# Second attention: maxima six units ahead instead of four, and another order of SyncE's transfers

## The chip, the cores and the metric

The kernel runs on one core of a Trainium2 chip. The metric is the device time of one execution in microseconds, the median of several.

## The reference, cut to what matters

Four layers follow one another on 1024 tokens of width 512: multi-head latent attention, a gated feed-forward layer, a second attention without a mask, and a dequantised linear layer, each with a layer norm before and after it and a residual sum. The change is in the second attention. It has 32 heads of 16 columns:

```python
B, S, H = x.shape
hd = H // HEADS
scale = 1.0 / np.sqrt(hd)
qkv = x @ attn_qkvw + attn_qkvb
...
scores = jnp.einsum('bhqd,bhkd->bhqk', q, k) * scale
probs = jax.nn.softmax(scores, axis=-1)
ctx = jnp.einsum('bhqk,bhkd->bhqd', probs, v)
ctx = jnp.transpose(ctx, (0, 2, 1, 3)).reshape(B, S, H)
return ctx @ attn_ow + attn_ob
```

## The kernel before, in words

`mha_heads` does the scores, the softmax and the product with v; `mha_tail` after it projects, normalises and runs the linear layer. The heads are taken in 8 groups of 4 (`GROUPS`). A group's queries are split in two halves of 512, and a half in 8 blocks of 128 keys, so that a group has 16 **units** (half, key block) and the whole has 128.

Each score needs its row's maximum before the exponential, so the scores are made twice. First TensorE computes them with the queries on the partitions (`maximum`, line 1599: one matmul of 512 keys for 128 queries of one head into one of three PSUM banks, `ah_ring`), and VectorE takes the negated maximum of each (`take_one`, line 1684). There are 64 such maxima in a group (32 for a half, a *batch*) and 512 in all, four for each unit. When a batch is done, VectorE joins the two key halves (`join`, line 1693) and turns the result into rows (`turn`, line 1702); SyncE writes these rows by four small DMAs into an extra row of `q_stack` (`put_max`, line 1511), where the second product subtracts them by itself: `scores` (line 1614) computes key-by-query scores minus maximum, ScalarE takes the exponential of 1024 columns at a time (line 1667), and `mix` (line 1629) adds up probabilities times v for four heads side by side. Columns of ones in v yield the sums of the softmax.

TensorE's order is written out by hand: before unit 0 it computes `FIRST` = 36 maxima; in unit n come the scores of one pair of heads, some maxima, the scores of the other pair, one more, the mix of the unit before, and some more. How many are done by then is

```python
upto = min(FIRST + 7 * n, HALF_MAX + LEAD + PER_UNIT * n)
```

with `HALF_MAX` = 32, `LEAD` = 4 * 4 = 16 and `PER_UNIT` = 4: the first units have 7 maxima each, until 16 maxima are ahead of the batch that the next half needs, then 4 each. A maximum m waits until VectorE has taken number m-3 (three banks). TensorE, VectorE and SyncE each work strictly in the order written.

When a half is done, ScalarE copies its result out of PSUM (`take_out`, line 1662). Class `Shares` divides by the sums: `put` (lines 1404 and 1407) moves sums and context by one DMA and four more; `invert` (line 1417) is VectorE's reciprocal of the sums, placed in VectorE's order of maxima at m = 32 (b + 1) + `LEAD` + 52 for batch b, that is at unit 13 of a group for its first half and at unit 5 of the next for its second; `spread_inverse` (lines 1422 and 1426) writes the inverse to HBM, waits for it and reads it back spread over 64 partitions; `divide` (from line 1433) is GpSimd's.

SyncE issues every DMA of this stage, in one order. Per group g from 1: `spread_inverse(g-1, 0)`, `put(g-1, 1)`, the loads of group g+2 (`load`, lines 1496 and 1499: twelve of 128 KB and one of 512 KB; only for g up to 5), `put_max(g, 1)`, `spread_inverse(g-1, 1)`, for g up to 4 `load_weights(g-1)` (lines 1516 to 1520: four of 256 KB for the last layer), `put(g, 0)`, `put_max(g+1, 0)`.

Of the kernel before, what the change touches and what calls it, by code (L numbers as in the profile page):

```python
# [52 lines left out]
GROUPS = H // 4  # L53
# [6 lines left out]
def wait(engine, semaphore, value):  # L60

    if isinstance(value, int) and value <= 0:
        return
    engine.wait_ge(semaphore, value)
# [1378 lines left out]
def mha_heads(nc, io, scratch, later, shares):  # L1443

    with ExitStack() as ctx:
# [4 lines left out]
        NUNIT = NHALF * NT  # L1450
        UNITS = GROUPS * NUNIT
        HALF_MAX = 4 * NT
        NMAX = NHALF * HALF_MAX
        TOTAL = NMAX * GROUPS
        PER_UNIT = NMAX // NUNIT
        LEAD = 4 * PER_UNIT
        FIRST = HALF_MAX + 4
        STACK_DMAS = 12
        q_stack = [sb(f"q_stack{i}", [P, 2, S], F32R) for i in range(DEPTH)]
# [24 lines left out]
        v_rows = scratch["v"].rearrange("(t p) n -> p t n", p=P)  # L1484
        rows_01 = scratch["rows_01"].rearrange("n (h s) -> n h s", h=4)
        stack_rows = lambda p, count: slice(64 * p, 64 * p + count)

        @block.sync
        def _(sp):
            def load(g):  # L1490
                a = g % DEPTH
                wait(sp, scores_ready, 2 * NUNIT * (g - DEPTH + 1))
                for p in range(2):
                    for kind, stack, parts in ((0, q_stack[a], (0, 0, 1)), (1, k_stack[a], (0, 1, 0))):
                        for n, part in enumerate(parts):
                            sp.dma_start(stack[64 * p + n * HD:64 * p + (n + 1) * HD, :, :].bitcast(F32),
                                         qk_rows[part, kind, g, p]).then_inc(stacks_in[a], 16)
                wait(sp, mixed, NUNIT * (g - DEPTH + 1))
                sp.dma_start(v[a][:], v_rows[:, :, 4 * g * 2 * HD:4 * (g + 1) * 2 * HD]).then_inc(v_in[a], 16)

            def put_ones(a):
                for p in range(2):
                    row = 64 * p + PARTS
                    sp.dma_start(k_stack[a][row:row + 1, :, :].bitcast(F32), rows_01[1:2, 0:2]).then_inc(stacks_in[a], 16)

            def put_max(g, half):
                sp.wait_ge(rows_ready, NHALF * g + half + 1)
                for head in range(4):
                    p, c = divmod(head, 2)
                    row = 64 * p + PARTS  # L1510
                    sp.dma_start(q_stack[g % DEPTH][row:row + 1, c, half * BANK:(half + 1) * BANK].bitcast(F32),
                                 rows[half][4 * head:4 * head + 4, :]).then_inc(rows_in[half], 16)

            def load_weights(k):
                wait(sp, weights_used, k)
                sp.dma_start(raw[:], io["o_w"][:, k, :]).then_inc(weights_in, 16)
                sp.dma_start(codes[:], io["qweight"][k * P:(k + 1) * P, :]).then_inc(weights_in, 16)
                for dst, src in ((zeros, io["zeros"]), (scales, io["scales"])):
                    rows = src[k * P // QGROUP:(k + 1) * P // QGROUP, :].unsqueeze(1)
                    sp.dma_start(dst[:], rows.to_broadcast([P // QGROUP, QGROUP, D])).then_inc(weights_in, 16)  # L1520

            def put_bias():
                sp.wait_ge(bias_split, 2)
                for n, part in enumerate((bias_hi, bias_lo)):
                    sp.dma_start(later["bias"][n:n + 1, :, :].bitcast(F32), part[:]).then_inc(bias_in, 16)

            for g in range(2):
                put_ones(g)
                load(g)
            put_max(0, 0)  # L1530
            put_ones(2)
            load(2)
            put_max(0, 1)
            sp.dma_start(bias_f[:], io["biases"]).then_inc(later_in, 16)
            shares.put(sp, 0, 0, out, out_taken)
            put_max(1, 0)
            for g in range(1, GROUPS):
                shares.spread_inverse(sp, g - 1, 0)
                shares.put(sp, g - 1, 1, out, out_taken)
                if DEPTH <= g + 2 < GROUPS:  # L1540
                    load(g + 2)
                put_max(g, 1)
                shares.spread_inverse(sp, g - 1, 1)
                if g <= ND:
                    load_weights(g - 1)
                if g == ND + 1:
                    put_bias()
                shares.put(sp, g, 0, out, out_taken)
                if g + 1 < GROUPS:
                    put_max(g + 1, 0)  # L1550
            shares.spread_inverse(sp, GROUPS - 1, 0)
            shares.put(sp, GROUPS - 1, 1, out, out_taken)
            sp.wait_ge(bias_in, 32)

# [37 lines left out]
        def _(pe):  # L1592
# [9 lines left out]
            def one_maximum(m):  # L1602
                wait(pe, max_taken, m - 2)
                maximum(m).then_inc(max_ready, 1)

            def scores(g, u, c):
                a = g % DEPTH
                half, j = divmod(u, NT)
                if j == 0 and c == 0:
                    pe.wait_ge(rows_in[half], 16 * 4 * (g + 1))  # L1610
                wait(pe, probs_ready, 2 * (NUNIT * g + u) + c - 1)
                for p in range(2):
                    rows = stack_rows(p, PARTS + 1)
                    last = nc.tensor.matmul(score_ps[c][:, p, :], k_stack[a][rows, c, j * P:(j + 1) * P],  # L1614
                                            q_stack[a][rows, c, half * BANK:(half + 1) * BANK], start=True, stop=True)
                last.then_inc(scores_ready, 1)
# [13 lines left out]
                                            start=j == 0, stop=j == NT - 1)  # L1630
                last.then_inc(mixed, 1)

            done = [0]

            def maxima(upto):

                while done[0] < min(upto, TOTAL):
                    one_maximum(done[0])
                    done[0] += 1

            maxima(FIRST)
            for g in range(GROUPS):
                for u in range(NUNIT):
                    n = NUNIT * g + u
                    upto = min(FIRST + 7 * n, HALF_MAX + LEAD + PER_UNIT * n)
                    scores(g, u, 0)
                    maxima(upto + 2)
                    scores(g, u, 1)
                    maxima(upto + 3)
                    if u:  # L1650
                        mix(g, u - 1)
                    elif g:
                        mix(g - 1, NUNIT - 1)
                    maxima(upto + 7 if n < 4 else upto + 4)
            mix(GROUPS - 1, NUNIT - 1)

        @block.scalar
        def _(act):
# [22 lines left out]
        def _(dve):  # L1681
# [26 lines left out]
            while m < TOTAL:  # L1708
# [5 lines left out]
                if m - 2 >= HALF_MAX * (joined + 1):  # L1714
                    join(joined)
                    joined += 1
                if m >= HALF_MAX * (inverted + 1) + LEAD + 13 * PER_UNIT:
                    shares.invert(dve, inverted)
# [303 lines left out]
```

## Time and profile before

| what | us |
|---|---|
| median of 3 runs | 1731.19 |
| lowest and highest of them | 1725.42, 1735.31 |
| profiled execution, its own time | 1732.04 |
| its span, first to last instruction | 1730.0 |
| second attention, first maximum to last mix | 1242.8 to 1648.4 |
| granted TensorE clock, mean, share of full | 0.928 |

The stage of this case takes about 405 us of the 1730. The clock has two levels, 1.2 GHz (shown as 0.5) and 2.4 GHz (1.0). Engines are named PE (TensorE; PEld its weight loads), DVE (VectorE), ACT (ScalarE), POOL (GpSimd) and SP (SyncE); what stands in square brackets behind a row is the engine's idle time before it and what ended that.

### The profile page before, as it was taken

Reading aid. Unit: us, or ns where it says so; the run is one execution under the profiler, and the core shown is the slowest. Engines: PE = TensorE matmul, PEld = TensorE weight load, DVE = VectorE, ACT = ScalarE, POOL = GpSimd, SP = SyncE. Lnnn points to the kernel's source line nnn. Section 1 sums busy time; section 2 is a strip of 40 time slices with the busy share of each in tenths; the row PEclk is TensorE's granted clock in tenths of the full one; section 3 lists DMA queues with packets and bytes.
Section 4 is the critical chain, followed back from the end, with each engine's and each line's share of the span. In section 5 each row is a group of like instructions: output and inputs, shape, how many; then the busy total and the mean of one; then the engine's idle time right before and its main releaser. Section 6 shows DMA issues by size and latency. Waiting matters only on the chain. (4 is left out here: it accounts for less than half of the span.)

```text
span 1730.0 us, 22896 instructions
## 1 busy us (share of the span) xinstructions
PE 1536.4 (89%) x8286; PEld 1011.5 (58%) x8286; DVE 1052.5 (61%) x1798; ACT 821.8 (47%) x1476; POOL 227.9 (13%) x222
## 2 busy tenths in 40 slices
PE   6958999999999999789369998969589999999987
PEld 4736666776667776568258887858333333333355
DVE  5735666666666666445253443644378989889546
ACT  5325666666666666322042222222026757667844
POOL 2751111111121111000000000000000322221110
PEclk9968999999999999989779999989759989989999
DMA  4242221221211211244322211025741444440001
GB/s 128 98 153 72 66 63 61 79 84 59 65 65 59 98 44 32 80 138 130 75 85 73 71 38 49 1 92 201 163 63 26 79 76 87 84 63 14 17 13 43
DMA packets 76157, 129.24 MB, mean 75 GB/s; under 512 B 12786, under 2 KB 42226, under 8 KB 74754
## 3 DMA queue, kind: packets, MB, share of 16 engines
q1 hardware_dynamic: 76052, 127.87, 26.6%
q8 instruction: 63, 1.03, 0.3%
q14 instruction: 42, 0.34, 0.1%
HBM read 89.55 MB, written 35.95 MB: 73 GB/s over the span
## 5 line engine op out<-in xcount | busy, mean ns | idle before, releaser
L1684 DVE TENSOR_REDUCE ah_minus_half<-ah_ring 128x1 f32<-128x512 f32 x512 | 318.2, 680 | 60.9 <-PE ah_ring L1599 60.9
L1667 ACT ACTIVATE ah_probs<-ah_score 128x1024 f32<-128x1024 f32 x256 | 248.3, 1022 | 158.3 <-PE ah_score L1614 157.8
L958 DVE TENSOR_REDUCE mh_minus_max<-mh_score 128x1 f32<-128x128 f32 (+7 forms) x256 | 193.7, 757 | 196.6 <-PE mh_score L772 196.3
L1599 PE MATMUL ah_ring<-ah_k_stack,ah_q_stack 48*128 48x512 f32 x512 | 211.7, 512 | 33.6 <-DMA ah_k_stack<-qk_scratch 17.7
L1599 PEld LDWEIGHTS ah_ring<-ah_k_stack,ah_q_stack 48*128 48x128 f32 x512 | 95.6, 208 | 214.2 <-DVE ah_minus_half L1684 188.8
L882 ACT ACTIVATE mh_probs<-mh_score,mh_minus_max 128x128 f32<-128x128 f32 (+7 forms) x256 | 189.9, 742 | 36.3 <-DVE mh_minus_max L958 33.9
L1614 PE MATMUL ah_score<-ah_q_stack,ah_k_stack 49*128 49x512 f32 x512 | 165.6, 463 | 11.9 <-DMA ah_q_stack<-ah_rows 10.4
L768 PE MATMUL mh_score<-kt_hi,mh_q_hi 128*128 128x512 f32 (+3 forms) x384 | 152.4, 397 | 2.1 <-ACT mh_probs L882 2.1
L1629 PE MATMUL ah_mix<-ah_probs,ah_v 128*32 128x512 f32 x1024 | 147.4, 650 | 0.6 <-ACT ah_probs L1667 0.6
L1031 POOL TENSOR_TENSOR mh_q_lo<-mh_pe,mh_q_hi 64x512 fp32r<-64x512 f32 x64 | 81.7, 1277 | 470.4 <-ACT mh_q_hi L868 466.8
L770 PE MATMUL mh_score<-kt_hi,mh_q_lo 128*128 128x512 f32 (+3 forms) x384 | 132.5, 345 | 0.0
L769 PE MATMUL mh_score<-kt_lo,mh_q_hi 128*128 128x512 f32 (+3 forms) x384 | 132.0, 344 | 0.0
L782 PE MATMUL mh_turn<-ident,mh_probs 128*128 128x128 f32 x672 | 107.7, 277 | 2.4 <-DVE mh_high_turned L967 0.4
L768 PEld LDWEIGHTS mh_score<-kt_hi,mh_q_hi 128*128 128x128 f32 x384 | 73.1, 190 | 59.1 <-ACT mh_probs L882 35.9
L892 ACT COPY mh_high_turned<-mh_turn 128x128 f32<-128x128 f32 (+3 forms) x128 | 54.6, 427 | 105.0 <-PE mh_turn L787 105.0
L808 PE MATMUL mh_mix<-mh_high_turned,ck 128*64 128x512 f32 (+3 forms) x512 | 102.8, 524 | 0.0
L1614 PEld LDWEIGHTS ah_score<-ah_q_stack,ah_k_stack 49*128 49x128 f32 x512 | 84.8, 202 | 29.0 <-ACT ah_probs L1667 12.9
L967 DVE COPY mh_high_turned<-mh_turn 128x512 f32<-128x512 f32 x128 | 87.5, 684 | 4.6 <-PE mh_turn L782 4.2
L787 PE MATMUL mh_turn<-ident,mh_probs 128*128 128x128 f32 x480 | 84.5, 274 | 0.0
L1248 DVE TENSOR_TENSOR d<-x,ff_up 128x512 f32 (+1 forms) x28 | 19.3, 688 | 100.9 <-PE ff_up L1178 100.9
L1208 ACT ACTIVATE x<-ff_gate 128x512 f32<-128x512 f32 x28 | 16.8, 599 | 128.7 <-PE ff_gate L1178 128.7
L770 PEld LDWEIGHTS mh_score<-kt_hi,mh_q_lo 128*128 128x128 f32 x384 | 73.2, 191 | 7.2
(244 smaller groups left out, 2943.5 us busy)
## 6 DMA issues: line engine op xcount, KB each, us to landing
mh_w<-in_w_pairs SPq DMA_DIRECT2D x16, 896.0 KB, 5.5
x<-in_w_inner SPq DMA_DIRECT2D x14, 768.0 KB, 4.2
pe_scratch<-fr_pe_out SPq DMA_DIRECT2D x4, 2048.0 KB, 6.5
mh_pe<-pe_scratch SPq DMA_DIRECT2D x16, 512.0 KB, 3.9
mh_spread<-inverse_scratch SPq DMA_DIRECT2D x64, 128.0 KB, 2.9
a_scratch<-mh_mixed SPq DMA_DIRECT2D x32, 256.0 KB, 2.4
a_in<-a_scratch SPq DMA_DIRECT2D x8, 1024.0 KB, 6.0
ah_q_stack<-qk_scratch SPq DMA_DIRECT2D x48, 128.0 KB
```

The source lines that it names most:

```text
L768: nc.tensor.matmul(out, q_hi[:, i % 2, e, q], m["kt_hi"][e][:, k], start=True, stop=False)
L769: nc.tensor.matmul(out, q_hi[:, i % 2, e, q], m["kt_lo"][e][:, k], start=False, stop=False)
L770: last = nc.tensor.matmul(out, q_lo[:, i % 2, e, q], m["kt_hi"][e][:, k], start=False, stop=not diagonal)
L782: last = nc.tensor.transpose(turn_ps[0][:, j, :], probs[:, s % 2, j * P:(j + 1) * P], ident[:])
L808: last = nc.tensor.matmul(mix_ps[e * CR:(e + 1) * CR, q0:BANK], m["ck"][:, j, 0:CR], high_turned[:, j, e, q0:BANK], start=j == 0, stop=j = ...
L882: nc.scalar.activation(probs[:, s % 2, 0:width], score_ps[s % 2][:, base:base + width], ACT.Exp, bias=minus_max[:, s % 4:s % 4 + 1], accum ...
L958: nc.vector.reduce_max(minus_max[:, s % 4:s % 4 + 1], score_ps[s % 2][:, base:base + width], AX.X, negate=True).then_inc(max_ready, 1)
L1599: return nc.tensor.matmul(ring[:, m % 3, :], q_stack[a][stack_rows(p, PARTS), c, t * P:(t + 1) * P], k_stack[a][stack_rows(p, PARTS), c, h ...
L1614: last = nc.tensor.matmul(score_ps[c][:, p, :], k_stack[a][rows, c, j * P:(j + 1) * P], q_stack[a][rows, c, half * BANK:(half + 1) * BANK] ...
L1629: last = nc.tensor.matmul(mix_ps[rows, :], v[a][:, j, rows], probs[:, 2 * (u % 2) + c, p * BANK:(p + 1) * BANK], start=j == 0, stop=j == N ...
L1667: nc.scalar.activation(probs[:, 2 * (u % 2) + c, :], score_ps[c][:].rearrange("p e n -> p (e n)"), ACT.Exp, scale=MHA_SCALE).then_inc(prob ...
L1684: nc.vector.reduce_max(minus_half[:, m:m + 1], ring[:, m % 3, :], AX.X, negate=True).then_inc(max_taken, 1)
```

## The change

`LEAD` is 24 instead of 16. A function `maxima_before` says how many maxima stand before each of the three places of a unit; with it TensorE's loop is written anew. In SyncE's loop `put_max(g, 1)` and `spread_inverse(g-1, 1)` now stand ahead of `load(g+2)`; `spread_inverse(g, 0)` is written at a loop's end instead of at the next one's start, which is the same place in the order.

```diff
--- before.py
+++ after.py
@@ -1453,7 +1453,7 @@
         NMAX = NHALF * HALF_MAX
         TOTAL = NMAX * GROUPS
         PER_UNIT = NMAX // NUNIT
-        LEAD = 4 * PER_UNIT
+        LEAD = 6 * PER_UNIT
         FIRST = HALF_MAX + 4
         STACK_DMAS = 12
         q_stack = [sb(f"q_stack{i}", [P, 2, S], F32R) for i in range(DEPTH)]
@@ -1485,6 +1485,12 @@
         rows_01 = scratch["rows_01"].rearrange("n (h s) -> n h s", h=4)
         stack_rows = lambda p, count: slice(64 * p, 64 * p + count)
 
+        def maxima_before(n, stage):
+
+            at = lambda unit: min(FIRST + 7 * unit, HALF_MAX + LEAD + PER_UNIT * unit, TOTAL)
+            now, then = at(n), at(n + 1)
+            return (now, min(now + (then - now + 1) // 2, then), min(now + (3 * (then - now) + 2) // 4, then))[stage]
+
         @block.sync
         def _(sp):
             def load(g):
@@ -1534,13 +1540,13 @@
             sp.dma_start(bias_f[:], io["biases"]).then_inc(later_in, 16)
             shares.put(sp, 0, 0, out, out_taken)
             put_max(1, 0)
+            shares.spread_inverse(sp, 0, 0)
             for g in range(1, GROUPS):
-                shares.spread_inverse(sp, g - 1, 0)
                 shares.put(sp, g - 1, 1, out, out_taken)
+                put_max(g, 1)
+                shares.spread_inverse(sp, g - 1, 1)
                 if DEPTH <= g + 2 < GROUPS:
                     load(g + 2)
-                put_max(g, 1)
-                shares.spread_inverse(sp, g - 1, 1)
                 if g <= ND:
                     load_weights(g - 1)
                 if g == ND + 1:
@@ -1548,7 +1554,7 @@
                 shares.put(sp, g, 0, out, out_taken)
                 if g + 1 < GROUPS:
                     put_max(g + 1, 0)
-            shares.spread_inverse(sp, GROUPS - 1, 0)
+                shares.spread_inverse(sp, g, 0)
             shares.put(sp, GROUPS - 1, 1, out, out_taken)
             sp.wait_ge(bias_in, 32)
 
@@ -1630,29 +1636,16 @@
                                             start=j == 0, stop=j == NT - 1)
                 last.then_inc(mixed, 1)
 
-            done = [0]
-
-            def maxima(upto):
-
-                while done[0] < min(upto, TOTAL):
-                    one_maximum(done[0])
-                    done[0] += 1
-
-            maxima(FIRST)
-            for g in range(GROUPS):
-                for u in range(NUNIT):
-                    n = NUNIT * g + u
-                    upto = min(FIRST + 7 * n, HALF_MAX + LEAD + PER_UNIT * n)
-                    scores(g, u, 0)
-                    maxima(upto + 2)
-                    scores(g, u, 1)
-                    maxima(upto + 3)
-                    if u:
-                        mix(g, u - 1)
-                    elif g:
-                        mix(g - 1, NUNIT - 1)
-                    maxima(upto + 7 if n < 4 else upto + 4)
-            mix(GROUPS - 1, NUNIT - 1)
+            done = 0
+            for n in range(UNITS + 1):
+                for stage in range(3):
+                    while done < maxima_before(n, stage):
+                        one_maximum(done)
+                        done += 1
+                    if n < UNITS and stage < 2:
+                        scores(n // NUNIT, n % NUNIT, stage)
+                    if n and stage == 2:
+                        mix((n - 1) // NUNIT, (n - 1) % NUNIT)
 
         @block.scalar
         def _(act):
```

**SyncE, group 1 of the second attention.** The names: `ah_q_stack<-ah_rows` are the rows of maxima, `qk_scratch` and `v_scratch` the loads of group 3, `inverse` and `spread` the inverse of the sums of group 0's second half, `ah_raw` to `ah_scales` the weights, `as_sums` and `as_c` the put of group 1's first half. Before:

```order
L1496 DMA ah_q_stack<-qk_scratch 16x2x1024 [waits ah_scores_ready]
L1496 DMA ah_q_stack<-qk_scratch 16x2x1024 x2
L1496 DMA ah_k_stack<-qk_scratch 16x2x1024 x3
...
L1499 DMA ah_v<-v_scratch 128x8x128 [waits ah_mixed]
L1511 DMA ah_q_stack<-ah_rows 1x4x128 [waits ah_rows_ready]
L1511 DMA ah_q_stack<-ah_rows 1x4x128 x3
L1422 DMA inverse_mha_scratch<-as_inverse 128x16 [waits as_inverse_ready]
L1426 DMA as_spread<-inverse_mha_scratch 64x1x512 [waits as_inverse_out1]
L1516 DMA ah_raw<-in_o_w 128x512
...
L1520 DMA ah_scales<-in_scales 128x1x512
L1404 DMA as_sums<-ah_out 128x1x16 [waits as_ready,ah_out_taken]
```

The change:

```order
L1517 DMA ah_q_stack<-ah_rows 1x4x128 [waits ah_rows_ready]
L1517 DMA ah_q_stack<-ah_rows 1x4x128 x3
L1422 DMA inverse_mha_scratch<-as_inverse 128x16 [waits as_inverse_ready]
L1426 DMA as_spread<-inverse_mha_scratch 64x1x512 [waits as_inverse_out1]
L1502 DMA ah_q_stack<-qk_scratch 16x2x1024 [waits ah_scores_ready]
L1502 DMA ah_q_stack<-qk_scratch 16x2x1024 x2
L1502 DMA ah_k_stack<-qk_scratch 16x2x1024 x3
...
L1505 DMA ah_v<-v_scratch 128x8x128 [waits ah_mixed]
L1522 DMA ah_raw<-in_o_w 128x512
...
L1526 DMA ah_scales<-in_scales 128x1x512
L1404 DMA as_sums<-ah_out 128x1x16 [waits as_ready,ah_out_taken]
```

The thirteen loads stand behind the rows and the inverse, directly ahead of the weights and of the sums.

**VectorE, the end of a batch.** `TENSOR_REDUCE` is a maximum, `RECIPROCAL` the inverse of the sums of two batches before. Before:

```order
L1693 TENSOR_TENSOR ah_minus_max<-ah_minus_half 128x4x2x2
L1684 TENSOR_REDUCE ah_minus_half<-ah_ring 128x1
L1702 STREAM_TRANSPOSE ah_rows<-ah_minus_max 32x32 x4
L1684 TENSOR_REDUCE ah_minus_half<-ah_ring 128x1
L1417 RECIPROCAL as_inverse<-as_sums 128x16
L1684 TENSOR_REDUCE ah_minus_half<-ah_ring 128x1 x30
```

The change:

```order
L1686 TENSOR_TENSOR ah_minus_max<-ah_minus_half 128x4x2x2
L1677 TENSOR_REDUCE ah_minus_half<-ah_ring 128x1
L1695 STREAM_TRANSPOSE ah_rows<-ah_minus_max 32x32 x4
L1677 TENSOR_REDUCE ah_minus_half<-ah_ring 128x1 x9
L1417 RECIPROCAL as_inverse<-as_sums 128x16
L1677 TENSOR_REDUCE ah_minus_half<-ah_ring 128x1 x22
```

The rows are turned eight maxima ahead of the inverse. Since every maximum is computed two units sooner, the inverse stays at the same unit and the rows come two units sooner.

**TensorE, unit 4 (the first that had four maxima before).** Before:

```order
L1614 MATMUL ah_score<-ah_q_stack,ah_k_stack 128x512 x2
L1599 MATMUL ah_ring<-ah_k_stack,ah_q_stack 128x512 x2
L1614 MATMUL ah_score<-ah_q_stack,ah_k_stack 128x512 x2
L1599 MATMUL ah_ring<-ah_k_stack,ah_q_stack 128x512
L1629 MATMUL ah_mix<-ah_probs,ah_v 32x512 x4
L1599 MATMUL ah_ring<-ah_k_stack,ah_q_stack 128x512
```

The change:

```order
L1620 MATMUL ah_score<-ah_q_stack,ah_k_stack 128x512 x2
L1605 MATMUL ah_ring<-ah_k_stack,ah_q_stack 128x512 x4
L1620 MATMUL ah_score<-ah_q_stack,ah_k_stack 128x512 x2
L1605 MATMUL ah_ring<-ah_k_stack,ah_q_stack 128x512
L1635 MATMUL ah_mix<-ah_probs,ah_v 32x512 x4
L1605 MATMUL ah_ring<-ah_k_stack,ah_q_stack 128x512 x2
```

Units 4 and 5 have seven maxima instead of four, unit 6 has six; the last fourteen units have none, where twelve had none.

## Rows read from the trace of the kernel before

**Rows 1.** Page, busy time of each engine over the span, with its share and instructions.

```profile
PE 1536.4 (89%) x8286; PEld 1011.5 (58%) x8286; DVE 1052.5 (61%) x1798; ACT 821.8 (47%) x1476; POOL 227.9 (13%) x222
```

**Rows 2.** Waits in 1242:1650: who waited for whom, us in total, times, longest.

```profile
PEld ah_ring L1599 <- DVE ah_minus_half L1684: 188.8, 292, 1.7
...
PE ah_score L1614 <- DMA ah_q_stack<-ah_rows: 10.4, 6, 5.0
```

**Rows 3.** Timeline, units of 7 and 4 maxima: start, us, engine, what [idle <-releaser].

```profile
1277.45 0.50 PEld L1599 LDWEIGHTS ah_ring<-ah_k_stack,ah_q_stack 48*128 48x128 f32 x3 [1.66 <-DVE ah_minus_half L1684]
...
1283.40 0.50 PEld L1599 LDWEIGHTS ah_ring<-ah_k_stack,ah_q_stack 48*128 48x128 f32 x3 [1.66 <-DVE ah_minus_half L1684]
...
1402.15 0.29 PEld L1599 LDWEIGHTS ah_ring<-ah_k_stack,ah_q_stack 48*128 48x128 f32 x1 [1.67 <-DVE ah_minus_half L1684]
...
1406.32 0.29 PEld L1599 LDWEIGHTS ah_ring<-ah_k_stack,ah_q_stack 48*128 48x128 f32 x1 [1.67 <-DVE ah_minus_half L1684]
...
1381.95 0.18 PEld L1599 LDWEIGHTS ah_ring<-ah_k_stack,ah_q_stack 48*128 48x128 f32 x1 [0.84 <-DVE ah_minus_half L1684]
...
1384.65 0.18 PEld L1599 LDWEIGHTS ah_ring<-ah_k_stack,ah_q_stack 48*128 48x128 f32 x1 [0.84 <-DVE ah_minus_half L1684]
...
1623.33 1.06 PE L1629 MATMUL ah_mix<-ah_probs,ah_v 128*32 128x512 f32 x8
...
1647.30 1.06 PE L1629 MATMUL ah_mix<-ah_probs,ah_v 128*32 128x512 f32 x8 [0.62 <-ACT ah_probs L1667]
```

**Rows 4.** Timeline of SyncE's queue, group 3: issue, us, what.

```profile
1431.95 1.51 SPq L1496 DMA_DIRECT2D ah_q_stack<-qk_scratch  x3
...
1440.08 2.52 SPq L1511 DMA_DIRECT2D ah_q_stack<-ah_rows  x4
...
1442.64 1.22 SPq L1422 DMA_DIRECT2D inverse_mha_scratch<-as_inverse  x1
...
1448.76 0.56 SPq L1426 DMA_DIRECT2D as_spread<-inverse_mha_scratch  x1
...
1449.36 0.46 SPq L1516 DMA_DIRECT2D ah_raw<-in_o_w  x1
...
1451.63 0.65 SPq L1404 DMA_DIRECT2D as_sums<-ah_out  x1
```

**Rows 5.** Timeline, three of TensorE's waits for rows of maxima.

```profile
1398.30 0.80 PE L1614 MATMUL ah_score<-ah_q_stack,ah_k_stack 49*128 49x512 f32 x2 [1.84 <-DMA ah_q_stack<-ah_rows]
...
1448.60 0.50 PE L1614 MATMUL ah_score<-ah_q_stack,ah_k_stack 49*128 49x512 f32 x2 [0.60 <-DMA ah_q_stack<-ah_rows]
...
1494.66 0.50 PE L1614 MATMUL ah_score<-ah_q_stack,ah_k_stack 49*128 49x512 f32 x2 [1.40 <-DMA ah_q_stack<-ah_rows]
```

**Rows 6.** Windows of 10 us: busy PE, PEld, DVE, ACT, POOL; granted clock, DMA share, GB/s.

```profile
1300.00:1310.00 10.00, 9.92 (x54) 4.22 (x51) 7.59 (x13) 6.36 (x7) 0.16 (x1) 0.74 0.00 0
...
1390.00:1400.00 10.00, 8.08 (x48) 3.29 (x40) 7.20 (x12) 4.80 (x6) 0.00 (x0) 0.87 0.76 107
...
1400.00:1410.00 10.00, 10.00 (x47) 3.91 (x47) 6.55 (x12) 5.53 (x7) 0.00 (x0) 0.62 0.44 133
...
1490.00:1500.00 10.00, 8.51 (x48) 3.68 (x48) 7.47 (x13) 6.12 (x8) 0.00 (x0) 0.82 0.66 128
...
1500.00:1510.00 10.00, 9.83 (x58) 3.79 (x52) 7.77 (x13) 6.16 (x7) 3.51 (x4) 0.84 0.20 66
...
1510.00:1520.00 10.00, 9.03 (x40) 3.85 (x40) 7.71 (x17) 4.62 (x5) 6.94 (x8) 0.67 0.06 16
```

**Rows 7.** DMA issues in 1240:1660: KB each, median us to landing.

```profile
inverse_mha_scratch<-as_inverse SPq DMA_DIRECT2D x15, 8.0 KB, 1.5
```

**Rows 8.** Timeline of VectorE and GpSimd, group 3.

```profile
1440.65 0.25 DVE L1417 RECIPROCAL as_inverse<-as_sums 128x16 f32<-128x16 f32 x1
...
1459.85 0.61 POOL L1573 CAST w_out_hi<-ah_raw 128x512 fp32r<-128x512 f32 x1 [31.82 <-DMA ah_scales<-in_scales]
...
1463.81 0.25 DVE L1417 RECIPROCAL as_inverse<-as_sums 128x16 f32<-128x16 f32 x1
```

## The prediction

> **What bounds the kernel now.** The page [rows 1] gives PE as the busiest engine over the whole kernel, 89%, but only the second attention is touched, so the waits of that stretch are read next. [rows 2]: PE's weight loads wait 188.8 us, in 292 short pieces, for a maximum on VectorE, and PE waits 10.4 us in six pieces for the rows of maxima. Five of that 10.4 is the first wait, which nothing hides before or after; the other five, together 5.4 us, stand at the middle of groups 1 to 5.
>
> The timeline gives the pace [rows 3]. At the full clock a unit of four maxima takes 1384.65 - 1381.95 = 2.70 us, with PE waiting 0.84 us for VectorE in it: the two go in lockstep over three banks, so **a VectorE stall passes on to PE**. At 1.2 GHz the same unit takes 4.17 us (1402.15 to 1406.32), a unit of seven maxima 5.95 us (1277.45 to 1283.40). Without maxima the last twelve units take (1647.30 - 1623.33) / 12 = 2.00 us.
>
> Why are the rows late? [rows 4], group 3: they are issued at 1440.08, which is when VectorE has turned them, and the unit that needs them stands ready at 1448.0, 8 us later: it starts at 1448.60 after a wait of 0.60 [rows 5]. But the thirteen loads went out from 1431.95 on, and the 8 KB inverse issued right behind the rows at 1442.64 holds SyncE until its landing, 1448.76. Both were behind the loads: the queue is drained about 16 us after the first load's issue. So maxima are early enough; the queue is the cause.
>
> Two of these waits cost more than themselves. After 1.84 us and 1.40 us of it [rows 5] the granted clock is low [rows 6]: 0.87 and 0.62 in 1390 to 1410, that is 2.6 + 7.6 = 10.2 us at 1.2 GHz, of which 9.3 after the wait; 0.82 and 0.84 in 1490 to 1510, 6.8 us. In low time PE does 2.70 / 4.17 of the work, a loss of 35%: 3.3 and 2.4 us. 1510 to 1520 have 6.6 us low too (0.67), without a wait for rows in them.
>
> **The change, what it gives.** The rows are issued two units sooner and ahead of the loads. Nothing is in front of them, and a transfer of that size lands 1.5 us after issue on an idle queue [rows 7]. All five waits go: -5.4 us, and the low clock after two of them: -5.7 us. Two more units at the end have no maxima: 2 x (2.70 - 2.00) = -1.4 us. The other 6.6 us of low clock (2.3 us lost) follow no wait that I remove; the timing around them shifts, so I count half: -1.2 us. Together **-13.7 us**.
>
> **What it costs at the start.** Eight maxima move into units 4 to 6, which then take 5.95 + 5.95 + 5.35 instead of 3 x 4.17: +4.7 us. PE is at 1.2 GHz there, and before, the clock rose at 1305.2 (0.74 in 1300 to 1310 [rows 6]), some 14 us after the last unit of seven (its mix ends near 1283.40 + 5.95, its last maxima near 1291). If it again needs 14 us of units of four, it is low 12.5 us longer, 4.4 us lost; if it rises at once, nothing. I take +2.5. Together **+7.2 us** (4.7 to 9.1). Joins and turns that no longer fall in VectorE's slack add at most 0.9.
>
> **What the moved loads run into.** In SyncE's order they come after `spread_inverse(g-1, 1)`, and directly ahead of the weights and of `put(g, 0)`, whose sums VectorE's next reciprocal waits for. Times of group 3, in the clock of before [rows 4, 8]:
> - The reciprocal of batch 5 ends at 1440.90 and stays at its unit. Its DMA is issued at 1440.95, lands 1.5 later, the spread takes 0.6 to issue: the first load goes out at 1443.1 instead of 1431.95, 11.1 us later.
> - Drained 16 us later: 1459.1.
> - The weights were issued from 1449.36 and had landed at 1459.85, when GpSimd began on them [rows 8]: 10.5 us, of which about 1.5 is the latency that a full queue hides and some 1.5 the spread before them. Behind the loads I count 7.5: 1466.6.
> - The sums, issued at about 1452, right behind the weights: 1467.1.
> - VectorE's reciprocal of batch 6 was at 1463.81; with the rows' wait of 0.6 us gone it is due at 1463.2. In the trace before it never waits here; now it stands 3.9, **rounded 4.0 us**. Behind it in VectorE's order are all further maxima, and PE waits for those.
>
> It happens in groups 1 to 4. Group 5 has loads but no weights: its sums land about 1459.6 on this scale, 3.6 us early. Groups 6 and 7 have no loads. So 4 x 4.0 = **+16.0 us**. Bounds: 2 us each if weights and loads overlap on the engines, 6 us if they take the full 10.5 after the drain. Each stall is longer than the two waits after which the clock fell, so each also brings 2.4 to 3.3 us of low-clock loss, 4 x 2.8 = **+11.2 us**; at least 0 if it does not fall. Rows of maxima for the next group stand in the same queue, behind the sums, and land near 1468, needed near 1469.5 plus the stall: covered, but with little to spare.
>
> SyncE's own issue time is unchanged (the same DMAs), GpSimd's weights come 7 us later and are needed only in the last layer: nothing.
>
> **Sum.** -13.7 + 7.2 + 16.0 + 11.2 = +20.7 us. The profiled execution took 1732.04, of which 1730.0 are the span, and comes to 1752.7; it stands 0.9 above the median of 1731.19, so on the median the forecast is **1752**.
>
> How strictly are transfers of one queue served in order? The row shows the inverse landing 6.1 us after issue behind the loads, against 1.5 alone [rows 4, 7]. The Trainium skill (DMA: Bandwidth & Descriptors, Queues, rings and completion order) says that each DMA engine takes its descriptors in ring order, but that completion is not FIFO per issuing engine, as a narrow transfer needs only some of the engines. By the first half the sums are late and the sum is as above; by the second half alone they could land 2 us after issue, and the result would be that of rival 1. The loads share out over all engines, as far as the inverse's lateness tells, so I side with the first half.
>
> **Rivals.**
> 1. *The sums are in time.* Place: VectorE's reciprocal at unit 13 of groups 1 to 4. It decides if loads, weights and sums land within 1463.2 - 1443.1 = 20.1 us of the first load's issue, instead of my 24.0. For it: the weights' windows (1400 to 1410, 133 GB/s at a DMA share of 0.44 [rows 6]) show engines half idle, so weights might overlap the loads' tail. Then no stall and no clock loss: -13.7 + 7.2 = -6.5, **1725** (1722 to 1727 with the start's bounds).
> 2. *Short stalls.* 2 us each with no fall of the clock: -6.5 + 8 = +1.5, **1733**, no change.
> 3. *Worse.* 6 us each with 3.3 us of clock, and a late rise at the start: -6.5 + 37.2 + 1.9 = +32.6, **1764**.
>
> That the change does not do what it says: the longer lead may be empty, since the rows were ready 8 us ahead already; then the reorder alone does all the good and the lead only costs its +7.2 - 1.4. That is within each case above.
>
> **How the numbers follow.** Forecast 0.62, its own range 1740 to 1762; rival 1 0.24, rival 2 0.08, rival 3 0.06. Half a per cent, about what a measurement of this kernel can tell from no change, is 8.7 us: below 1722.5 is faster. Rival 1 lies near that edge, and I put 0.10 of its 0.24 beyond it. Faster 0.10, same 0.14 + 0.08 = 0.22, slower 0.62 + 0.06 = 0.68. The range takes in most of rival 1 and reaches to rival 3: 1724 to 1764.
>
> **What would show it.** Right: no PE wait on `ah_rows` after the first; a new wait of VectorE's L1417 on `as_sums`, four times, 4 us each, with the clock at 0.5 for 7 to 10 us after each; loads issued 11 us later; GpSimd's first weight cast 7 us later; the clock's rise near 1312 to 1322. Wrong: if L1417 waits for nothing but its last batch, the drain was quicker than I reckon and rival 1 holds; if stalls come without low clock, the +11.2 is wrong; if the rows of the next group's first half are late, the queue is longer than counted.

## The result, and the profile of the changed kernel

| what | before | changed |
|---|---|---|
| median, us | 1733.25 (4 runs on this chip, 1725.42 to 1741.92) | 1753.0 (4 runs, 1749.35 to 1754.76) |
| ratio to the kernel before | | 1.012, 95% interval 1.0091 to 1.0149 |
| profiled execution, its own time | 1732.04 | 1751.42 |
| its span | 1730.0 | 1749.4 |
| first maximum to start of the last mix | 1242.79 to 1647.30 = 404.5 | 1242.52 to 1665.51 = 423.0 |
| granted clock, mean | 0.928 | 0.921 |

The changed kernel is slower by 1.2%. The forecast was 1752. Of the 19.4 us that the span grew, 18.5 lie in the second attention, so only that stage is read.

The page's first row, as in [rows 1], shows 10 us more of PE's busy time, though its work is the same: it ran longer at the low clock (a mean of 0.921 against 0.928).

```profile
PE 1546.6 (88%) x8286; PEld 1017.9 (58%) x8286; DVE 1049.7 (60%) x1798; ACT 821.9 (47%) x1476; POOL 227.6 (13%) x222
```

The waits of the changed kernel in 1242:1670, the view of [rows 2] (who waited for whom: us in total, times, longest):

```profile
PEld ah_ring L1605 <- DVE ah_minus_half L1677: 207.3, 295, 6.1
...
DVE as_inverse L1417 <- DMA as_sums<-ah_out: 36.4, 5, 14.4
...
PE ah_ring L1605 <- DVE ah_minus_half L1677: 26.8, 18, 5.2
...
PE ah_score L1620 <- DMA ah_q_stack<-ah_rows: 5.0, 1, 5.0
```

The rows of maxima now delay PE once, by the 5.0 us of the stage's first wait; the other five waits are gone. In their place VectorE's reciprocal waits for the sums, 36.4 us in five waits. The longest, 14.4, comes behind the last maximum, where PE waits for nothing of VectorE's; such a wait every kernel of this study has, with 10.4 us where the lead is four. The other four, 22.0 us together, stand in groups 1 to 4, one in each. And PE's line of waits for VectorE's maxima, which has many small pieces, has 5.2 us as its longest.

One of the four, that of group 3, in three views. First VectorE's timeline (start, us, engine, what, idle time before it and what ended it); the first row is the reciprocal of the second half of group 2, the second that of the first half of group 3:

```profile
1455.62 0.25 DVE L1417 RECIPROCAL as_inverse<-as_sums 128x16 f32<-128x16 f32 x1
...
1483.60 0.25 DVE L1417 RECIPROCAL as_inverse<-as_sums 128x16 f32<-128x16 f32 x1 [5.90 <-DMA as_sums<-ah_out]
```

Then SyncE's queue in between (issue, time that the issue took, what), to be read beside [rows 4]:

```profile
1455.90 0.33 SPq L1422 DMA_DIRECT2D inverse_mha_scratch<-as_inverse  x1
...
1457.92 1.39 SPq L1502 DMA_DIRECT2D ah_q_stack<-qk_scratch  x3
...
1467.36 5.33 SPq L1526 DMA_DIRECT2D ah_scales<-in_scales  x1
1472.79 2.52 SPq L1404 DMA_DIRECT2D as_sums<-ah_out  x1
```

The first load goes out 2.3 us after the first reciprocal. The sums are issued behind the last weight, at 1472.79, and VectorE has them at 1483.6: 10.8 us after issue, where a transfer of this size alone lands after 1.5 [rows 7]. GpSimd's first work on the weights, the row that answers to the second of [rows 8], starts at the same moment:

```profile
1483.53 0.61 POOL L1579 CAST w_out_hi<-ah_raw 128x512 fp32r<-128x512 f32 x1 [37.37 <-DMA ah_scales<-in_scales]
```

So weights and sums came in together, 25.7 us after the first load. The Trainium skill (DMA: Bandwidth & Descriptors, Queues, rings and completion order) says that a DMA engine consumes the descriptors of a ring in order, and the trace agrees: the sums did not overtake the weights in front of them. The windows, with the columns of [rows 6], tell the two parts of these 25.7 us apart:

```profile
1459.00:1476.00 17.00, 16.03 (x104) 6.00 (x96) 15.88 (x30) 12.52 (x14) 0.00 (x0) 1.00 1.06 155
1476.00:1483.00 7.00, 3.17 (x24) 1.01 (x16) 1.47 (x3) 2.40 (x3) 0.00 (x0) 1.00 0.34 109
```

For 17 us the DMA engines are taken up throughout (share 1.06), in the last 7 us to a third (0.34), much as in the weights' own window in the kernel before (0.44 in 1400 to 1410 [rows 6]). These idle engines did not make the weights land sooner.

Last PE, which passes the stall on, and its clock. The timeline row shows the wait; the windows (us, busy PE, PEld, DVE, ACT, POOL, granted clock, DMA share, GB/s) cut the 12 us around it in steps of two:

```profile
1484.46 0.79 PE L1605 MATMUL ah_ring<-ah_k_stack,ah_q_stack 48*128 48x512 f32 x1 [5.21 <-DVE ah_minus_half L1677]
...
1491.83 0.18 PEld L1605 LDWEIGHTS ah_ring<-ah_k_stack,ah_q_stack 48*128 48x128 f32 x1 [0.84 <-DVE ah_minus_half L1677]
```

```profile
1480.00:1482.00 2.00, 0.00 (x0) 0.00 (x0) 0.00 (x0) 0.00 (x0) 0.00 (x0) 1.00 0.26 98
1482.00:1484.00 2.00, 0.00 (x0) 0.00 (x0) 0.40 (x2) 0.00 (x0) 0.47 (x1) 0.78 0.15 42
1484.00:1486.00 2.00, 1.54 (x6) 1.14 (x7) 2.00 (x4) 0.29 (x1) 1.86 (x3) 0.50 0.05 4
1486.00:1488.00 2.00, 2.00 (x12) 0.63 (x10) 1.98 (x4) 1.76 (x2) 1.84 (x3) 0.50 0.15 58
1488.00:1490.00 2.00, 2.00 (x14) 0.98 (x7) 0.34 (x1) 0.00 (x0) 1.86 (x3) 0.52 0.02 7
1490.00:1492.00 2.00, 2.00 (x16) 0.60 (x14) 2.00 (x4) 1.92 (x2) 1.92 (x2) 1.00 0.00 0
```

The clock is still at its upper level (1.00) while PE stands idle in 1480 to 1482, falls in 1482 to 1484 (0.78: 0.9 us low), stays at 0.5 and is back before 1490. Of 6.8 us at 1.2 GHz some 1.3 lie before PE resumes at 1484.46, where they cost nothing.

The start of the stage, the windows that answer to the first of [rows 6]:

```profile
1310.00:1320.00 10.00, 10.00 (x42) 3.48 (x40) 6.41 (x11) 5.78 (x7) 0.00 (x0) 0.50 0.04 9
1320.00:1330.00 10.00, 9.92 (x52) 4.14 (x48) 7.55 (x16) 5.34 (x6) 0.00 (x0) 0.70 0.03 8
```

Here the clock rises at 1326 (0.70 in 1320 to 1330, 6.0 us low), not at 1305.2 as before.

**Where the time went.** The reciprocals (L1417) divide the stage into equal pieces of eight units, so their starts, counted from the stage's first maximum, serve as a ruler. A half without any disturbance takes 22.1 us, which is what the last full halves of both kernels take. Last row: start of the last mix.

| batch | before | changed | e1 | e2 | f1 | f2 |
|---|---|---|---|---|---|---|
| 0 | 79.2 | 89.2 | 77.9 | 85.5 | 75.5 | 84.0 |
| 1 | 101.3 | 111.3 | 100.0 | 107.6 | 97.6 | 106.2 |
| 2 | 124.2 | 138.2 | 129.8 | 131.5 | 120.0 | 128.5 |
| 3 | 146.3 | 161.7 | 154.7 | 153.5 | 142.1 | 150.6 |
| 4 | 174.6 | 189.6 | 183.1 | 175.8 | 164.2 | 172.8 |
| 5 | 197.9 | 213.1 | 209.6 | 197.9 | 186.3 | 194.8 |
| 6 | 221.0 | 241.1 | 239.6 | 220.2 | 208.5 | 217.0 |
| 7 | 243.1 | 264.6 | 263.1 | 242.2 | 230.6 | 239.1 |
| 8 | 269.5 | 292.1 | 291.4 | 264.6 | 253.2 | 261.2 |
| 9 | 295.1 | 315.6 | 314.9 | 286.6 | 275.3 | 283.3 |
| 10 | 317.9 | 337.7 | 339.2 | 308.8 | 297.4 | 305.4 |
| 11 | 339.9 | 359.8 | 365.0 | 330.9 | 319.5 | 327.5 |
| last mix | 404.5 | 423.0 | 429.6 | 394.1 | 384.2 | 390.8 |

In the columns of before and of the changed kernel:

- Start, up to batch 0: 89.2 - 79.2 = +10.0.
- Batches 2, 4, 6 and 8 of the changed kernel stand 26.9, 27.9, 28.0 and 27.5 behind the one before: the four waits, +22.0.
- Batches 3, 5, 7 and 9 stand 23.5 behind, 1.4 over the clean 22.1: this is what is left of the low clock after a stall, +5.6.
- The kernel before has 0.8, 6.2, 1.2, 1.0, 4.3, 3.5 and 0.7 over 22.1 in its halves: its waits for rows and its low clock, -17.7.
- From batch 11 to the last mix: 64.6 before, 63.2 changed, -1.4.

The sum is 10.0 + 22.0 + 5.6 - 17.7 - 1.4 = +18.5, the 18.5 measured.

### The profile page after: what moved, and what is told of

Read it like the earlier page. It is cut to its first block and busy times, and to the rows that moved or that the text cites. A ratio compares the mean times of both kernels' runs of the same rounds, so it can differ in the third digit from the quotient of the medians.

```text
span 1749.4 us, 22896 instructions
## 1 busy us (share of the span) xinstructions
PE 1546.6 (88%) x8286; PEld 1017.9 (58%) x8286; DVE 1049.7 (60%) x1798; ACT 821.9 (47%) x1476; POOL 227.6 (13%) x222
## 5 line engine op out<-in xcount | busy, mean ns | idle before, releaser
L1605 PE MATMUL ah_ring<-ah_k_stack,ah_q_stack 48*128 48x512 f32 x512 | 216.5, 526 | 50.3 <-DVE ah_minus_half L1677 26.8
L882 ACT ACTIVATE mh_probs<-mh_score,mh_minus_max 128x128 f32<-128x128 f32 (+7 forms) x256 | 189.6, 741 | 36.5 <-DVE mh_minus_max L958 33.9
```

The costliest lines, as they stand in the source:

```text
L882: nc.scalar.activation(probs[:, s % 2, 0:width], score_ps[s % 2][:, base:base + width], ACT.Exp, bias=minus_max[:, s % 4:s % 4 + 1], accum ...
L1605: return nc.tensor.matmul(ring[:, m % 3, :], q_stack[a][stack_rows(p, PARTS), c, t * P:(t + 1) * P], k_stack[a][stack_rows(p, PARTS), c, h ...
```

## The experiments

All are edits of the changed kernel. Ratios are to the kernel before, with their 95% intervals; times are medians, with the lowest and highest run in brackets; e1 to e4 ran on one chip, f1 to f4 on one chip.

**e1: the new order of SyncE, but a lead of four units.** Is it the order or the lead that costs?

```diff
-        LEAD = 6 * PER_UNIT
+        LEAD = 4 * PER_UNIT
```

> SyncE's new order, but maxima only four units ahead. Theory A (the moved loads delay the sums; the lead costs at the start): the start's 10 us and the end's -1.4 go back, but rows of maxima are now issued right before the inverse and hold SyncE 2.5 us, so loads start 1.9 us later than in the changed kernel and VectorE's four waits for the sums grow from 5.5 to about 7.4 us each: 1733 + 19, about 1752 us, ratio to before 1.007 to 1.014. Rival B (the lead of six is what costs, the waits for the sums are a side show): about 1731, ratio 1.000 or below.

Measured 1759.75 us (1756.92 to 1761.12), ratio 1.0159 (1.0123 to 1.0195). Waits in 1242:1680:

```profile
DVE as_inverse L1417 <- DMA as_sums<-ah_out: 40.7, 6, 10.4
...
PE ah_score L1620 <- DMA ah_q_stack<-ah_rows: 5.0, 1, 5.0
```

The reorder alone removes the waits for rows, as both changes together do, but the kernel is slower still: by 6.6 us in the traces' stage (429.6 against 423.0) and by 0.4% in the ratios, whose intervals overlap. So the lead is not only a cost. My own figure was about 8 us too low, which is what the low clock after the stalls took more: the halves behind them stand 13.7 us in all over 22.1, against 5.6 in the changed kernel. The waits in groups 1 to 4 are 7.71, 6.28, 7.90 and 6.19 us, and group 5, which has no weights, waits 2.22: together 30.3 against 22.0. The timeline of group 3 shows why (VectorE's two reciprocals, SyncE's inverse and first load):

```profile
1455.48 0.25 DVE L1417 RECIPROCAL as_inverse<-as_sums 128x16 f32<-128x16 f32 x1
...
1457.46 0.44 SPq L1422 DMA_DIRECT2D inverse_mha_scratch<-as_inverse  x1
...
1459.60 1.39 SPq L1502 DMA_DIRECT2D ah_q_stack<-qk_scratch  x3
...
1485.46 0.25 DVE L1417 RECIPROCAL as_inverse<-as_sums 128x16 f32<-128x16 f32 x1 [7.90 <-DMA as_sums<-ah_out]
```

With a lead of four the rows are turned one maximum before the reciprocal, so their four DMAs, 2.5 us to issue, stand directly in front of the inverse: the first load goes out 4.1 us after the reciprocal, not 2.3. The 1.8 us more are most of the 2.0 us by which this wait is longer (7.90 against 5.90). The longer lead puts eight maxima between the two. In groups 2 and 4 the loads also start 1.8 us later, but from first load to sums it took 24.2 us instead of 25.5 and 25.2, so the waits are 0.5 and 0.7 longer; in group 1 they start 1.1 us later and the sums took 25.7 us instead of 23.9 (a wait of 7.71 against 4.87). After a stall the low clock costs 1.4 to 4.4 us (batch 5 stands 26.5 behind batch 4).

**e2: a lead of six, SyncE's old order.**

```diff
                 shares.put(sp, g - 1, 1, out, out_taken)
-                put_max(g, 1)
-                shares.spread_inverse(sp, g - 1, 1)
                 if DEPTH <= g + 2 < GROUPS:
                     load(g + 2)
+                put_max(g, 1)
+                shares.spread_inverse(sp, g - 1, 1)
```

> Maxima six units ahead, SyncE's order as before. Theory A: no wait of VectorE for the sums in groups 1 to 4; rows are issued right behind the loads and land when these have drained, so the five waits of TensorE for rows shrink from 0.6 to 1.84 us to 0 to 0.5 us; start +10.0, end -1.4, waits -5, low clock after them -5.7 or more: about 1729 us, ratio 0.995 to 1.001. Rival B: as slow as the changed kernel, 1753, ratio 1.01.

Measured 1726.04 us (1723.35 to 1728.62), ratio 0.9972 (0.9944 to 1.0000). Waits in 1242:1645:

```profile
DVE as_inverse L1417 <- DMA as_sums<-ah_out: 14.4, 1, 14.4
...
PE ah_score L1620 <- DMA ah_q_stack<-ah_rows: 7.5, 5, 5.0
```

With the loads in their old place the sums are in time in groups 1 to 4 (the one wait left is the harmless one at the end). The place of the loads alone costs 1753.0 - 1726.0 = 27 us (1.5% by the ratios), more than the whole loss of the change. The rows of maxima wait 1.87 us once and 0.2 three times, 2.5 us in place of before's 5.4; so six units of lead do help them, against my reading of [rows 4] that the queue alone was the cause. Batch 0 comes 6.3 us later than before. And after the wait of 1.87 us the clock does not fall (a row of the timeline, then a window):

```profile
1360.96 0.50 PE L1620 MATMUL ah_score<-ah_q_stack,ah_k_stack 49*128 49x512 f32 x2 [1.87 <-DMA ah_q_stack<-ah_rows]
```

```profile
1360.00:1370.00 10.00, 8.63 (x54) 3.37 (x54) 8.02 (x17) 7.00 (x8) 0.00 (x0) 1.00 0.35 108
```

**e3: the new order, but the weights behind the sums and the rows.** Are the sums late because of the loads or because of loads and weights together?

```diff
-                if g <= ND:
-                    load_weights(g - 1)
                 if g == ND + 1:
                     put_bias()
...
                 if g + 1 < GROUPS:
                     put_max(g + 1, 0)
+                if g <= ND:
+                    load_weights(g - 1)
```

> The changed kernel with the loads of weights moved behind the rows of maxima of the next group, so that only the thirteen loads stand ahead of the sums. Theory A: sums land 7 us sooner, the four waits of 5.5 us shrink to 0 to 1 us, and the clock does not fall after them: 1753 - 22 - 8 = 1723, up to 1729 with small waits left; ratio 0.994 to 0.998. Rival C (the thirteen loads alone already make the sums late): waits of 3 us or more stay, ratio 1.003 or above.

Measured 1726.28 us (1723.55 to 1737.08), ratio 0.9985 (0.9960 to 1.0010). Waits in 1242:1645:

```profile
DVE as_inverse L1417 <- DMA as_sums<-ah_out: 14.4, 1, 14.4
...
PE ah_score L1620 <- DMA ah_q_stack<-ah_rows: 5.0, 1, 5.0
```

Group 3 in the timeline (first load, sums, and VectorE's reciprocal of them, which has no wait):

```profile
1444.90 1.39 SPq L1502 DMA_DIRECT2D ah_q_stack<-qk_scratch  x3
...
1452.66 0.58 SPq L1404 DMA_DIRECT2D as_sums<-ah_out  x1
...
1464.47 0.25 DVE L1417 RECIPROCAL as_inverse<-as_sums 128x16 f32<-128x16 f32 x1
```

The sums are issued 7.8 us after the first load instead of 14.9, and the reciprocal at 1464.47 finds them. With the loads alone in front of them the sums are in time, if barely (see f4); the megabyte of weights on top is what made them late. And neither rows nor sums cost anything here, yet the kernel's time cannot be told from the one before: the start has its clock low until 1320 (75.6 us from the first maximum; such times are taken from windows, each low for 2 x (1 - clock) of its length).

**e4: the order as changed, the reciprocals of first halves three units later.** If the stall is only a matter of when the sums are due, asking later should cure it.

```diff
-                if m >= HALF_MAX * (inverted + 1) + LEAD + 13 * PER_UNIT:
+                if m >= HALF_MAX * (inverted + 1) + LEAD + (13 if inverted % 2 else 16) * PER_UNIT:
```

> The changed kernel with VectorE's reciprocal of each group's first half three units (about 8 us) later in its order; SyncE's order and all transfers as in the changed kernel. Theory A (a late landing costs only by what stands behind the waiting reciprocal): the sums land as late as before, but VectorE does not wait, TensorE has no stall and no low clock at these places: 1723 to 1729 us, ratio 0.994 to 0.998. Rival D (the transfers themselves slow the engines or something else in the stretch waits too): ratio 1.003 or above with the four waits gone.

Measured 1729.62 us (1722.90 to 1734.19), ratio 0.9994 (0.9974 to 1.0014). Waits in 1242:1650, and the longest of PE's for rows after the first:

```profile
DVE as_inverse L1417 <- DMA as_sums<-ah_out: 14.4, 1, 14.4
...
PE ah_score L1620 <- DMA ah_q_stack<-ah_rows: 7.2, 4, 5.0
```

```profile
1383.94 0.79 PE L1620 MATMUL ah_score<-ah_q_stack,ah_k_stack 49*128 49x512 f32 x2 [1.43 <-DMA ah_q_stack<-ah_rows]
```

The waits for sums are gone, and 23 of the 27 us with them; the ratio lies between what A and D expected, nearer to A. The queue is now felt by the next in it: the rows of the next group's first half are late three times, by 1.43, 0.19 and 0.57 us, and after the 1.43 the clock is low for 13.7 us. In the changed kernel itself these rows were covered by the stall ahead of them.

**f1: a lead of four, the old order, and the load of v alone behind the rows.** The rows then have 1.5 MB ahead of them, not 2 MB, and the weights keep their old distance to the sums. Where the first three groups are loaded, `load_v` is called right behind `load`.

```diff
-        LEAD = 6 * PER_UNIT
+        LEAD = 4 * PER_UNIT
...
+
+            def load_v(g):
+                a = g % DEPTH
                 wait(sp, mixed, NUNIT * (g - DEPTH + 1))
                 sp.dma_start(v[a][:], v_rows[:, :, 4 * g * 2 * HD:4 * (g + 1) * 2 * HD]).then_inc(v_in[a], 16)
...
-                put_max(g, 1)
-                shares.spread_inverse(sp, g - 1, 1)
                 if DEPTH <= g + 2 < GROUPS:
                     load(g + 2)
+                put_max(g, 1)
+                if DEPTH <= g + 2 < GROUPS:
+                    load_v(g + 2)
+                shares.spread_inverse(sp, g - 1, 1)
```

> SyncE's order and the lead of four as in the kernel before, with one move: of the thirteen loads only the twelve of q and k stand ahead of the rows of maxima, the 512 KB of v stand behind them. Theory A (rows were late because of the loads ahead of them alone): the rows land some 3 us sooner, all five waits of 0.6 to 1.84 us go, with the low clock after them; no wait for the sums; the start as before: 1731 - 5.4 - 5.7 - up to 3.6 = 1717 to 1721 us, ratio 0.992 to 0.995. Rival E (a lead of six is needed to get rid of the waits): waits for rows stay, ratio 0.998 or above.

Measured 1713.3 us (1712.27 to 1714.44), ratio 0.9908 (0.9873 to 0.9943): faster than both kernels, and 4 us below what was expected. In its trace 3.7 us of the gain are the start (75.5 against 79.2), where nothing was meant to change. Waits in 1242:1635:

```profile
DVE as_inverse L1417 <- DMA as_sums<-ah_out: 10.4, 1, 10.4
...
PE ah_score L1627 <- DMA ah_q_stack<-ah_rows: 5.2, 2, 5.0
```

After the first wait PE loses 0.2 us to rows, and the only wait for sums is the harmless one at the end. The table above shows nearly every half at 22.1.

**f2: the same with a lead of six**, to price the lead by itself.

> As the run with v late, but maxima six units ahead. It differs from that one in the lead alone, and neither should wait, so it prices the lead: theory A, +10.0 at the start (seven maxima in units 4 and 5, six in unit 6, and the clock's rise some 20 us later) and -1.4 at the end, 8.6 us slower than with four: 1726 to 1730 us. Rival E: the lead costs nothing, both within 2 us of each other.

Measured 1720.37 us (1718.10 to 1724.25), ratio 0.9949 (0.9930 to 0.9968). Waits in 1242:1640:

```profile
DVE as_inverse L1417 <- DMA as_sums<-ah_out: 14.4, 1, 14.4
...
PE ah_score L1627 <- DMA ah_q_stack<-ah_rows: 5.3, 2, 5.0
```

This too is 6 us below what was expected, and the difference fits theory A. The lead costs 1720.4 - 1713.3 = 7.1 us: batch 0 comes 84.0 - 75.5 = 8.5 later, and the end gives 1.4 back. The windows show the clock's rise, first of f1 and then of f2:

```profile
1280.00:1290.00 10.00, 10.00 (x34) 4.56 (x30) 7.38 (x13) 3.07 (x3) 0.00 (x0) 0.50 0.51 79
1290.00:1300.00 10.00, 9.18 (x50) 3.27 (x48) 8.03 (x17) 5.29 (x6) 0.00 (x0) 0.85 0.00 1
1300.00:1310.00 10.00, 9.65 (x60) 3.63 (x61) 9.35 (x16) 8.06 (x9) 0.39 (x2) 1.00 0.03 5
```

```profile
1300.00:1310.00 10.00, 10.00 (x40) 4.23 (x44) 7.56 (x13) 4.32 (x5) 0.26 (x2) 0.55 0.00 0
1310.00:1320.00 10.00, 9.75 (x60) 3.33 (x52) 8.33 (x15) 7.09 (x8) 0.00 (x0) 0.94 0.07 16
```

f1 is low until 1293, f2 in all but 1 of the 10 us from 1300, and until 1311.

**f3: f1 with five maxima instead of seven in the first units.**

```diff
-            at = lambda unit: min(FIRST + 7 * unit, HALF_MAX + LEAD + PER_UNIT * unit, TOTAL)
+            at = lambda unit: min(FIRST + 5 * unit, HALF_MAX + LEAD + PER_UNIT * unit, TOTAL)
```

> As the run with v late and a lead of four, but the lead is built up by five maxima a unit instead of seven, over twelve units instead of four. Theory F (at the start TensorE is kept at 1.2 GHz by units in which it waits for VectorE's seven reductions; with five it is busy throughout and the clock rises sooner): the clock is at 2.4 GHz 10 to 20 us sooner, 3 to 7 us of the stage saved: 1711 to 1717 us. Rival G (the rise has nothing to do with how many maxima a unit has, and at 2.4 GHz a unit of five takes 3.0 us instead of 2.7 for the same work): no change against seven, within 2 us.

Measured 1716.22 us (1709.36 to 1725.09), ratio 0.9942 (0.9914 to 0.9971). In the profile the clock rises 13 us sooner, at 1279, and the stage takes 382.4 us against 384.2, but the median is not below that of f1. The ten runs spread over 16 us, and the time goes with the mean granted clock: 0.938 to 0.942 in the five below 1714 us, 0.927 to 0.928 in the four above 1722; the profile is of a run at 0.942. Inconclusive.

**f4: e3 with the same five for seven.**

> The kernel of the run with the weights last (lead of six, no stalls left) with five maxima a unit instead of seven while the lead is built up, over twenty units. Theory F: the start's cost of the lead of six, 10 us, is mostly low clock and seven reductions a unit; the rise comes 15 to 25 us sooner and 6 to 10 us are saved: 1716 to 1720 us. Rival G: within 2 us of 1726.

Measured 1719.58 us (1714.44 to 1725.03), ratio 0.9946 (0.9927 to 0.9965), 6.7 us below e3 (on another chip, and the intervals of the ratios just overlap), with the clock low for 35.0 us of the stage's start instead of 75.6. So the even start is worth something where the lead is six and the clock would rise late. The sums' waits show 2.5 us again beside the last one's 14.4 (waits in 1242:1630):

```profile
DVE as_inverse L1417 <- DMA as_sums<-ah_out: 16.9, 4, 14.4
```

They stand in groups 1 to 3, with nothing but the loads in front of the sums. Group 1 (SyncE's first load, VectorE's reciprocal):

```profile
1344.88 1.39 SPq L1502 DMA_DIRECT2D ah_q_stack<-qk_scratch  x3
...
1365.18 0.25 DVE L1417 RECIPROCAL as_inverse<-as_sums 128x16 f32<-128x16 f32 x1 [1.05 <-DMA as_sums<-ah_out]
```

That is 20.3 us from first load to sums; in groups 2 and 3 it is 18.8 and 19.1. In e1's group 5, which has no weights either, it is 20.2. So the loads alone bring the sums to the edge of being late.

## Why the prediction was right, and which terms were off

The forecast of 1752 met 1753.0, and its mechanism was the one found: sums behind loads and weights, VectorE waiting four times, PE with it. e1 shows that the order alone brings the stalls, e2 that they go with the old order, e3 that the weights between loads and sums decide, and rival 1, the sums in time, is ruled out by the four waits. But the sum came out because terms off in both directions met.

| term | predicted | measured in the traces |
|---|---|---|
| waits and low clock of before that go, without the end | -12.3 | -17.7 |
| end, two more units without maxima | -1.4 | -1.4 |
| start | +7.2 (4.7 to 9.1) | +10.0; +8.5 between f1 and f2 |
| four stalls | +16.0 | +22.0 |
| low clock after them | +11.2 | +5.6 |
| sum | +20.7 | +18.5 |

- *The stall.* I had the sums at 24.0 us after the first load and due at 20.1; group 3 shows 25.7 and 19.8 (1483.60 - 5.90 - 1457.92). The term that was too small is not the weights' share but the loads': 16 us until the queue is drained, and 0.5 more for the sums, where the sums behind loads alone took 18.8 to 20.3 us (f4, and group 5 of e1). The weights then add 5.4 to 6.9 us to reach 25.7, not 7.5. The same holds for group 5, whose sums were to be 3.6 us early: in e1 they took 20.2 us and were 2.2 late. The cast follows the reciprocal of batch 5 by 27.9 us instead of 19.2 [rows 8]: 8.7 later, predicted 7. Group 1 waited 4.87, the others 5.46 to 5.90.
- *The clock after a stall.* Forecast 7 to 10 us low after each, lost in full at 35%. It was low 6.8, some 1.3 of it while PE still stood; at 35% the other 5.5 would cost 1.9, and the halves show 1.4, instead of 2.8. I took it from the waits of [rows 5], where nearly all low time lay in work (9.3 of 10.2 us behind the first of them). Stall and clock together are 27.6 against 27.2 only by chance.
- *What goes.* I counted the low clock of the five windows of [rows 6] from 1390 on, 23.6 us, and took half of the last as staying. The trace has 30.6 us low: 1410 to 1430 (0.89 and 0.94) and 1520 to 1530 (0.82) were left out. At 35% that is 10.7 us, with the 5.4 of the waits 16.1 of the 17.7 that the seven halves stand above 22.1, and all of it went.
- *The start.* The clock rose at 1326, after my 1312 to 1322, and the term came out beyond its upper bound in this trace. In the cleaner pair f1 and f2 it is 8.5. The new loop also deals out the seven maxima of units 0 to 3 as 4, 1 and 2 instead of 2, 1 and 4; what that does was not tried by itself, but e1, which has it with a lead of four, comes to batch 0 at 77.9 against 79.2. That the rise is late with a lead of six is shown by five profiles (low for 65.0, 71.4, 75.6, 75.8 and 83.6 us from the first maximum, against 48.6, 58.6 and 62.4 with four); why within these it varies by 14 to 19 us is open.
- *The lead as empty.* The remark that the reorder alone does all the good holds for the waits for rows, which e1 has lost too. That the lead then only costs was wrong: with the loads behind, the lead shortens the stalls, 22.0 us in all against 30.3 (e1), and with the loads ahead it makes the rows' waits shorter (e2).
- The loads went out later as forecast; the rows of the next group's first half had little to spare, as said: take the stall away and they wait (e4).
- *SyncE's issue time.* It was called unchanged and put at nothing. The last weight took SyncE 4.6 to 6.5 us to issue and the sums 2.1 to 2.8, so the sums were issued 14.9 us after the first load in group 3. It seems to have cost nothing beyond the weights' own lateness, as both landed together, but no run separates the two.

## What to carry to other kernels

When an urgent small transfer is moved ahead of bulk ones on a queue, look at what the bulk now stands in front of: here the rows gained, and the sums, for which a whole engine waits, lost more. Count the queue's drain up to the next small transfer that someone waits for, all bulk ahead of it included, and split the bulk so that each small one has only part of it in front (f1, which moves one load of 512 KB behind the rows, is 0.9% faster than the kernel before). Work that is brought forward to gain slack is not free while the clock is low: price it where it lands.

## What the hardware showed that was not expected

- Issuing a DMA can itself become slow. In the changed kernel SyncE's issue of the last weight transfer took 5.33 us and that of the sums 2.52 (rows above), where [rows 4] has 0.46 for the first weight transfer and 0.65 for the sums. In e1 the last weight transfers took 4.8 to 6.1 us. In e3's group 3, where the weights follow 16 us after the first load, the sums took 0.58. But it is not the weights as such: in e3's group 5, which has none, the four context transfers behind thirteen loads, two small bias transfers and the sums took 8.06 us to issue, against 2.5 to 3.9 in its other groups. In both cases sixteen transfers had been issued within 10 us ahead of the slow issues. That a full queue holds SyncE is the reading that fits; no run isolates it.

```profile
1542.58 8.06 SPq L1407 DMA_DIRECT2D as_c<-ah_out  x4
```

- What the low clock costs after a wait does not follow from the wait's length: after PE's stalls of 5.2 us the loss was 1.4 us each, in the half with the wait of 1.84 us of [rows 5] it was 4.4 (6.2 over 22.1, less the wait), and after e4's wait of 1.43 us the clock was low for 13.7 us. After e2's wait of 1.87 us it did not fall at all, and after e1's stalls of more than 6 us the loss was 1.4 to 4.4. Part of the low time lies in the long stall; the rest of the difference is open.
- The clock's rise at the stage's start came between 35 and 84 us after the first maximum, and earliest where the first units had five maxima instead of seven (35.2 and 35.0).
